# Two attention layers and their FFNs on one core: an order of its own for every auxiliary step, rotation in one layer, the norms on another engine

## The chip, the cores and the metric

The kernel runs on one core of a Trainium2 chip. The metric is the device time of one execution in microseconds. Six units of the core matter: TensorE (PE, with its weight loads PEld), VectorE (DVE), ScalarE (ACT), GpSimd (POOL), SyncE (SP), which only issues DMAs here, and the DMA engines.

## What is computed

Eight sequences of 512 rows and 128 features go through two layers. A layer is a causal attention with 16 heads of 8 features and a gated FFN, each behind a norm and with a residual sum. Only the second attention rotates its queries and keys. The reference, cut to that:

```python
def attn_a(x, WQ, WK, WV, WO):
    Q, K, V = (jnp.einsum('bsd,hkd->bhsk', x, W) for W in (WQ, WK, WV))
    scores = jnp.einsum('bhqd,bhkd->bhqk', Q, K) / math.sqrt(d_k)
    probs = jax.nn.softmax(jnp.where(causal, scores, -jnp.inf), axis=-1)
    return jnp.einsum('bhsv,hdv->bsd', jnp.einsum('bhqk,bhkv->bhqv', probs, V), WO)
# attn_b: the same with q = rope(q), k = rope(k) and scores / sqrt(128)
def ffn(x, W_r, W_k, W_v, mu_r, mu_k):          # x_prev: x one row earlier
    xr, xk = mu_r * x + (1 - mu_r) * x_prev, mu_k * x + (1 - mu_k) * x_prev
    return sigmoid(xr @ W_r.T) * (jnp.square(relu(xk @ W_k.T)) @ W_v.T)
x = x + attn_a(norm(x)); x = x + ffn(norm(x))
x = x + attn_b(norm(x)); x = x + ffn(norm(x))
```

## The kernel before

A unit is one sequence in one layer; there are 16, of which 0 to 7 are layer 0. Every engine runs its own instruction stream, all of them written by the same loop: bodies u = -2 to 17, in each body four slots s = 0 to 3, in each slot twelve steps i. The engines meet through semaphores alone; nothing else sets the order. What stands in a stream at a step is what `body(u)` of that engine writes there.

**The attention of a unit** is done for four groups g of four heads. Pass 1 (`pass1`, PE) makes scores with queries in rows; `row_max` (DVE) reduces each to its row maximum, `split_max` (POOL) splits the maxima into three bf16 parts, `max_t` (PE transposes, ACT copies) turns them, and `put_max` (SP, four DMAs) puts them beside the operand `aug`. Pass 2 (`pass2`, PE) makes scores with keys in rows, with the maximum already taken off; `exps` (ACT) makes the probabilities `probs`; `mask` (POOL) clears what lies above the diagonal; `times_v` (PE) multiplies by v into `pv`. In body u pass 1 works on group s of unit u, pass 2 on the group two slots behind, `times_v` on the one three slots behind. `P1_LIST` and `P2_LIST` say which query (or key) tile and heads a step takes; head j lies in rows 0 or 64 of `aug`, by j % 2. Pass 1 writes a ring of three banks `p1`, pass 2 one of three banks `p2`, so PE can be at most three steps ahead of DVE and of ACT.

**The rest of a unit** is eleven kinds of rounds through one PSUM bank, `shared`: PE fills it, another engine empties it, and the next round waits for that. `ROUNDS` says at which slot and step PE does which round, and for which unit (u-2 to u+2): `xn_t` (transposes of the normalised input), `qproj`, `kproj`, `vproj`, `max_t`, `onat` and `attn_t` (transposes of the attention's output), `oproj`, `fx_t` (transposes for the FFN), `fk`, `fr`, `fv` (its products). ACT and DVE empty the bank at the same step.

**The norms:** `first_stats`, `stats` and `mean_var` on DVE, `inv_std` on POOL (variance plus epsilon, power -0.5, negated mean, bias), `normalise` on ACT, in four pieces of 128 columns.

**Queries and keys** pass through `qk`, `rotate_cos` (DVE, 128x512 a side), `swap` (SP), `rotate` (POOL, two instructions of 128x1024), then `cast_part` (ACT) and `rest` (POOL) split them into three bf16 `parts`; `send_terms` (SP, six DMAs) writes them out and `fetch_terms` reads them back into `aug`. This is done for all units but unit 0, since the table holds a plain scale for layer 0. **v** is copied by ACT into `v_nat` and by POOL (`place_v`) into the operand `v_aug`.

SP issues its DMAs in the order of its `body`, and waits at each for what that one needs:

```python
fetch_terms(u, 1); put_max(u - 1, 3); send_terms(u + 1); fetch_terms(u, 2); put_max(u, 0)
fetch_terms(u, 3); put_max(u, 1); swap(u + 2); fetch_terms(u + 1, 0); put_max(u, 2)
```

## Time and profile before

| what | us |
|---|---|
| median of 3 runs (lowest, highest) | 823.18 (822.27, 826.36) |
| the profiled execution | 821.57 |
| its span | 819.6 |
| PE busy, share of the span | 679.3, 83% |
| DVE busy | 543.9, 66% |
| ACT busy | 547.0, 67% |
| POOL busy | 466.9, 57% |
| mean granted clock of PE | 0.925 of 2.4 GHz |

All rows below come from the profiled execution. Its own time lies 0.2% below the median of the runs. Busy shares are means over the whole span; what a stretch waits for is seen in a timeline of that stretch. In a timeline row the bracket holds the idle time of that engine just before the instruction, and what ended it. Consecutive instructions of an engine overlap by some hundredths of a us, so a row's duration is a little more than the distance to the next.

### The profile page before, as it was taken

Reading aid. Unit: us, or ns where it says so; the run is one execution under the profiler, and the core shown is the slowest. Engines: PE = TensorE matmul, PEld = TensorE weight load, DVE = VectorE, ACT = ScalarE, POOL = GpSimd, SP = SyncE. Lnnn points to the kernel's source line nnn. Section 1 sums busy time; section 2 is a strip of 40 time slices with the busy share of each in tenths; the row PEclk is TensorE's granted clock in tenths of the full one; section 3 lists DMA queues with packets and bytes.
Section 4 is the critical chain, followed back from the end, with each engine's and each line's share of the span. In section 5 each row is a group of like instructions: output and inputs, shape, how many; then the busy total and the mean of one; then the engine's idle time right before and its main releaser. Section 6 shows DMA issues by size and latency. Waiting matters only on the chain.

```text
span 819.6 us, 17146 instructions
## 1 busy us (share of the span) xinstructions
PE 679.3 (83%) x5440; PEld 291.6 (36%) x5440; DVE 543.9 (66%) x2446; ACT 547.0 (67%) x1185; POOL 466.9 (57%) x844
## 2 busy tenths in 40 slices
PE   2359798889898888889898888889898888989864
PEld 0113233434343333434343333434333333434233
DVE  3266777775868587676868587676768676777220
ACT  2326778676777677676777678676777777777711
POOL 3263856483857567483857567483856657444321
PEclk9999998999989899999999899999989998989885
DMA  6352323222232323222232323222232323110200
GB/s 189 98 140 67 119 71 113 65 63 78 67 118 67 98 67 116 62 58 88 67 117 67 98 66 118 61 59 86 67 117 67 98 66 108 51 41 23 79 13 13
DMA packets 53498, 66.06 MB, mean 81 GB/s; under 512 B 5280, under 2 KB 38944, under 8 KB 53280
## 3 DMA queue, kind: packets, MB, share of 16 engines
q1 hardware_dynamic: 53408, 64.97, 28.1%
q8 instruction: 43, 0.70, 0.4%
q14 instruction: 47, 0.39, 0.2%
HBM read 29.03 MB, written 27.26 MB: 69 GB/s over the span
## 4 chain that ended last, share of the span: by engine, by line
PE 60%; POOL 12%; DVE 8%; issue 8%; ACT 7%; DMA 2%; SPq 2%; POOLq 0%; ACTq 0%; DVEq 0%
PE pv L377 17%; PE p L347 10%; PE p L363 6%; PE shared L405 5%; PE shared L449 4%; PE shared L457 3%; DVE spill L628 3%; POOL rstd L813 2%; PE shared L436 2%; PE shared L416 2%; POOL probs L792 2%; PE shared L442 2%; PE shared L464 2%; ACT probs L496 2%; DVE bn L641 2%
## 5 line engine op out<-in xcount | busy, mean ns | idle before, releaser
L628 DVE CUSTOM_DVE_ANT_0 spill<-p,causal 128x128 bf16<-128x128 f32 (+3 forms) x1024 | 444.9, 485 | 175.0 <-PE p L347 171.9
L496 ACT ACTIVATE probs<-p 128x512 f32<-128x512 f32 (+2 forms) x768 | 373.5, 528 | 72.8 <-PE p L363 69.7
L792 POOL TENSOR_SCALAR_AFFINE_SELECT probs<-probs 128x512 f32<-128x512 f32 x256 | 165.8, 656 | 245.0 <-ACT probs L496 222.3
L347 PE MATMUL p<-aug 48*128 48x128 bf16 (+3 forms) x1024 | 244.2, 320 | 37.7 <-DVE rmax L628 28.4
L363 PE MATMUL p<-aug 51*128 51x512 bf16 (+3 forms) x1024 | 232.0, 317 | 12.5 <-ACT probs L496 10.1
L377 PE MATMUL pv<-probs,v_aug 128*32 128x512 f32 (+3 forms) x2048 | 209.4, 484 | 0.0
L347 PEld LDWEIGHTS p<-aug 48*128 48x128 bf16 x1024 | 72.6, 96 | 238.6 <-DVE rmax L628 134.4
L628 DVE DVE_READ_ACCUMULATOR2_ANT rmax<- 128x1 f32 x1024 | 84.5, 83 | 0.1
L363 PEld LDWEIGHTS p<-aug 51*128 51x128 bf16 x1024 | 69.5, 95 | 34.5 <-ACT probs L496 24.9
L377 PEld LDWEIGHTS pv<-probs,v_aug 128*32 128x32 f32 x2048 | 41.6, 111 | 60.6 <-issue 51.0
L557 ACT ACTIVATE xn<-x_mid,nbias,rstd 128x128 f32<-128x128 f32 x64 | 31.2, 493 | 35.4 <-POOL nbias L817 31.8
L405 PE MATMUL shared<-xn_t,w_all 128*128 128x512 f32 x64 | 41.3, 731 | 14.1 <-DVE gated L702 10.9
L519 ACT COPY qk<-shared 128x512 f32<-128x512 f32 x32 | 18.7, 585 | 44.9 <-PE shared L405 44.9
L416 PE MATMUL shared<-ident_b,nmax_p 128*12 128x128 bf16 x256 | 25.4, 223 | 23.8 <-ACT attn_t L533 16.7
L828 POOL TENSOR_TENSOR qk_rest<-qk_sw,rope 128x1024 f32<-128x1024 f32 x15 | 35.4, 2357 | 16.2 <-DMA qk_sw<-qk 16.2
L841 POOL TENSOR_TENSOR qk_rest<-qk_rot,parts 128x512 f32<-128x512 f32 x32 | 36.9, 1157 | 12.9 <-ACT parts L571 12.9
L529 ACT COPY nmax_t<-shared 12x512 bf16<-12x512 bf16 x64 | 36.1, 563 | 8.6 <-PE shared L416 8.6
L694 DVE TENSOR_TENSOR qk_rot<-qk,rope 128x512 f32<-128x512 f32 x32 | 22.1, 691 | 26.7 <-ACT qk L519 26.7
L557 ACT ACTIVATE xn<-x_sb,nbias,rstd 128x128 f32<-128x128 f32 x64 | 30.2, 484 | 10.1 <-POOL nbias L817 8.4
L843 POOL TENSOR_TENSOR parts<-qk_rest,parts 128x512 bf16<-128x512 f32 x32 | 37.0, 1157 | 0.0
L832 POOL TENSOR_TENSOR qk_rot<-qk_rot,qk_rest 128x1024 f32<-128x1024 f32 x15 | 35.4, 2359 | 2.2 <-POOL qk_rest L828 0.2
L457 PE MATMUL shared<-w_mix,fx 128*128 128x128 f32 x256 | 34.6, 291 | 0.8 <-ACT k_relu L542 0.7
(71 smaller groups left out, 698.0 us busy)
## 6 DMA issues: line engine op xcount, KB each, us to landing
aug<-terms SPq DMA_DIRECT2D x128, 192.0 KB, 3.8
terms<-parts SPq DMA_DIRECT2D x32, 384.0 KB, 3.2
terms<-parts SPq DMA_DIRECT2D x32, 256.0 KB, 3.2
qk_sw<-qk SPq DMA_DIRECT2D x30, 256.0 KB, 3.6
terms<-parts SPq DMA_DIRECT2D x32, 128.0 KB, 3.3
aug<-nmax_t SPq DMA_DIRECT2D x256, 3.0 KB
x_sb<-in_x SPq DMA_DIRECT2D x8, 256.0 KB, 5.7
out<-x_sb SPq DMA_DIRECT2D x8, 256.0 KB, 3.0
```

Source lines behind the costliest of these rows:

```text
L347: last = pe.matmul(out[:, n_, :], aug[row:row + TERM_ROWS, 0, pair, qt * P:(qt + 1) * P], aug[row:row + TERM_ROWS, 1, pair, 0:length], sta ...
L363: last = pe.matmul(p2[:, i % RING, m * width:(m + 1) * width], aug[row:row + AUG_ROWS, 1, pair, kt * P:(kt + 1) * P], aug[row:row + AUG_RO ...
L377: last = pe.matmul(pv[OW * j:OW * (j + 1), kt * P:SEQ], v_aug[:, kt, g // 2, g % 2, j, :], probs[g % 2][:, j, P_OFF[kt]:P_OFF[kt] + SEQ - ...
L405: last = pe.matmul(shared[:, :], weight(v, w), xn_t[v % 2][:, :], start=True, stop=True)
L416: last = pe.transpose(shared_b[0:4 * PARTS, tile_t(t)], nmax_p[:, t, :, :, :].rearrange("p a b k -> p (a b k)"), ident_b[:, :])
L457: last = pe.matmul(shared[:, tile_t(t)], fx[:, at:at + P], w_mix[:, 0, old, :], start=(old == 0), stop=(old == 1))
L496: act.activation(dst, src, ACT.Exp).then_inc(exp_done, 1)
L557: act.activation(xn[which][:, t * P:(t + 1) * P], x[:, t * P:(t + 1) * P], ACT.Identity, scale=rstd[which][:, t:t + 1], bias=nbias[which][ ...
L628: last = dve.tensor_tensor_reduce(out=spill[:, g % 2, GH * P * (qt * (qt + 1) // 2) + j * length:GH * P * (qt * (qt + 1) // 2) + (j + 1) * ...
L792: pool.affine_select(out=blk, in_=blk, compare_op=ALU.is_ge, fill=0.0, base=0, pattern=[[0, GH], [1, P]], channel_multiplier=-1).then_inc( ...
L841: pool.tensor_tensor(qk_rest[:, half], qk_rot[:, half], parts[:, 0, side, :], ALU.subtract).then_inc(rest0, 1)
L843: pool.tensor_tensor(parts[:, 2, side, :], qk_rest[:, half], parts[:, 1, side, :], ALU.subtract).then_inc(part2, 1)
```

## The change

Nothing of what is computed changes. Five things do:

- Every auxiliary step has a place of its own on each engine: ACT, DVE, POOL and PE no longer share one step in `ROUNDS`, and the bodies are tables of `if s == ...: if i == ...:`. Most rounds move. `attn_t` goes from step 2 of slot 0 to 6, `oproj` from 5 to 10, the second norm's statistics from slot 0 to slot 1, `fx_t` from step 3 of slot 1 to 9, `fk` from 8 to 11, `fr` to slot 2, `kproj` to slot 3, `vproj` to slot 0 of its own unit's body. A body -3 comes ahead, for statistics alone.
- Queries and keys are rotated in layer 1 alone. In layer 0 ACT's copy from the bank applies the scale and writes `qk_rot` directly.
- `normalise` runs on POOL, in one instruction with mean and inverse deviation; negated mean and bias are gone.
- ACT copies v straight into `v_aug`, in two instructions; `v_aug` is held twice, by the unit's parity; `v_nat` and `place_v` are gone.
- Pass 1 takes query tile 3 first and tile 0 last. On SP `send_terms` stands after `fetch_terms(u, 3)`, and `swap` last.

```diff
-P1_LIST = [(0, [0, 2]), (0, [1, 3]), (1, [0, 2]), (1, [1, 3])] + [(2, [j]) for j in range(4)] + [(3, [j]) for j in range(4)]
+P1_LIST = [(3, [j]) for j in range(4)] + [(2, [j]) for j in range(4)] + [(1, [0, 2]), (1, [1, 3]), (0, [0, 2]), (0, [1, 3])]
...
 ROUNDS = [
-    [(2, "attn_t", -2, 0), (4, "max_t", -1, 3), (5, "oproj", -2, 0)],
+    [(3, "vproj", 0, 0), (4, "max_t", -1, 3), (6, "attn_t", -2, 0), (10, "oproj", -2, 0)],
...
 def turned(v):
-    return v > 0
+    return v >= BATCH
+def turns(v):
+    return max(v - BATCH, 0)
...
+        def v_operand(v, kt, g, j):
+            return v_aug[:, v % 2, kt * BANKS + g // 2, j, :, :].rearrange("p s c -> p (s c)")[:, HW * (g % 2):HW * (g % 2) + OW]
...
                 fetch_terms(u, 1)
                 put_max(u - 1, 3)
-                send_terms(u + 1)
                 fetch_terms(u, 2)
                 put_max(u, 0)
                 fetch_terms(u, 3)
+                send_terms(u + 1)
                 put_max(u, 1)
-                swap(u + 2)
                 fetch_terms(u + 1, 0)
                 put_max(u, 2)
+                swap(u + 2)
...
+                if g == 0 and kt == 0:
+                    pe.wait_ge(taken["vproj"], v + 1)
...
+                    if turned(v):
...
+                        act.copy(qk[:, half], shared[:, :]).then_inc(taken[name], 1)
+                    else:
+                        act.wait_ge(part0, v * 2)
+                        act.wait_ge(rest0, v * 2)
+                        act.wait_ge(made[name], due(act, v + 1))
+                        act.activation(qk_rot[:, half], shared[:, :], ACT.Identity,
+                                       scale=1.0 if side else DH ** -0.5).then_inc(taken[name], 1)
+                elif name == "vproj":
+                    act.wait_ge(pv_full, due(act, (v - 1) * GROUPS))
...
+                    for side in range(2):
+                        last = act.copy(v_aug[:, v % 2, :, :, 2 * side, 0:DH], src[:, :, side, :, :])
...
-                        if (s, i) in ((0, 10), (0, 11), (1, 0), (1, 1)):
-                            normalise(u - 2, 1, x_mid, (i + 2) % STEPS)
...
-                pool.tensor_tensor(nmean[which][:, :], zero_t[:, :], mv[which][:, :, 0], ALU.subtract).then_inc(ln_nmean[which], 1)
...
+            def normalise(v, which, x, t):
+                if not active(v):
+                    return
+                if t == 0:
+                    pool.wait_ge(ln_rstd[which], due(pool, v + 1))
+                    pool.wait_ge(made["xn_t" if which == 0 else "fx_t"], due(pool, v))
+                pool.tensor_scalar(xn[which][:, t * P:(t + 1) * P], x[:, t * P:(t + 1) * P], mv[which][:, t, 0:1],
+                                   rstd[which][:, t:t + 1], ALU.subtract, ALU.mult).then_inc(ln_done[which], 1)
...
+                            if i == 10:
+                                mask(u - 1, 2, 1)
+                                rotate(u + 1, 1)
+                                rotate(u + 1, 2)
```

Three places in the instruction streams, as they stand now. On PE, the first steps of slot 0 in a steady body, before (L347 is pass 1, L363 pass 2, L377 `times_v`, L430 `attn_t`):

```order
L347 MATMUL p<-aug 128x128 x2
L363 MATMUL p<-aug 128x512
L347 MATMUL p<-aug 128x128 x2
L363 MATMUL p<-aug 128x512
L347 MATMUL p<-aug 128x256 x2
L363 MATMUL p<-aug 128x512
L377 MATMUL pv<-probs,v_aug 32x512 x4
L430 MATMUL shared<-ident,attn 128x128 x4
```

And in the changed kernel (L346, L362, L378; L411 is `vproj`):

```order
L346 MATMUL p<-aug 128x512
L362 MATMUL p<-aug 128x512
L346 MATMUL p<-aug 128x512
L362 MATMUL p<-aug 128x512
L378 MATMUL pv<-probs,v_aug 32x512 x4
L346 MATMUL p<-aug 128x512
L362 MATMUL p<-aug 128x512
L346 MATMUL p<-aug 128x512
L362 MATMUL p<-aug 128x512
L411 MATMUL shared<-w_all,xn_t 128x128 x4
```

Both passes now have the same width in a step, `pv` comes one step earlier, and another round stands there.

On ACT, from the end of slot 0 into slot 1, before (L496 exps, L557 `normalise`, L504 `out_copy`, L538 the copy of `fx_t`):

```order
L496 ACTIVATE probs<-p 128x2x128
L557 ACTIVATE xn<-x_mid,nbias,rstd 128x128
L504 COPY o_t<-pv 128x512
L496 ACTIVATE probs<-p 128x2x128
L557 ACTIVATE xn<-x_mid,nbias,rstd 128x128
L496 ACTIVATE probs<-p 128x512
L557 ACTIVATE xn<-x_mid,nbias,rstd 128x128
L496 ACTIVATE probs<-p 128x512
L557 ACTIVATE xn<-x_mid,nbias,rstd 128x128
L496 ACTIVATE probs<-p 128x512 x2
L538 COPY fx<-shared 128x512
```

And in the changed kernel (L531 exps, L539 `out_copy`, L606 and L609 `cast_part`, L548 the copy of `xn_t`, L575 that of `max_t`, L584 that of `fx_t`):

```order
L539 COPY o_t<-pv 128x512
L531 ACTIVATE probs<-p 128x2x128
L531 ACTIVATE probs<-p 128x512 x2
L606 CAST parts<-qk_rot 128x512 x2
L531 ACTIVATE probs<-p 128x512
L548 COPY xn_t<-shared 128x512
L531 ACTIVATE probs<-p 128x512
L531 ACTIVATE probs<-p 128x384
L575 COPY nmax_t<-shared 12x512
L531 ACTIVATE probs<-p 128x384 x3
L531 ACTIVATE probs<-p 128x2x256
L584 COPY fx<-shared 128x512
```

The normalisations are gone from ACT; both casts of `qk_rot` stand together after two exps of slot 1, ahead of the copies of `xn_t` and `max_t`, and the copy of `fx_t` comes nine steps into the slot.

On POOL, around the rotation of a layer 1 unit, before (L851 `add_ffn`, L792 `mask`, L828 and L832 `rotate`, L766 to L783 `split_max`):

```order
L851 TENSOR_TENSOR x_sb<-gated,x_mid 128x512
L792 AFFINE_SELECT probs<-probs 128x4x128
L828 TENSOR_TENSOR qk_rest<-qk_sw,rope 128x1024
L832 TENSOR_TENSOR qk_rot<-qk_rot,qk_rest 128x1024
L792 AFFINE_SELECT probs<-probs 128x4x128 x3
L766 CAST nmax_p<-rmax 128x16
```

And in the changed kernel (L867 and L869 `inv_std`, L878 `normalise`, L858 `mask`, L895 and L899 `rotate`, L832 the first of `split_max`):

```order
L867 TENSOR_TENSOR ve<-mv,eps_t 128x4
L869 TENSOR_TENSOR rstd<-ve,mhalf 128x4
L878 TENSOR_SCALAR xn<-x_sb,mv,rstd 128x128 x4
L858 AFFINE_SELECT probs<-probs 128x4x128
L895 TENSOR_TENSOR qk_rest<-qk_sw,rope 128x1024
L899 TENSOR_TENSOR qk_rot<-qk_rot,qk_rest 128x1024
L858 AFFINE_SELECT probs<-probs 128x4x128
L832 CAST nmax_p<-rmax 128x16
```

The rotation moves from slot 3 to the end of slot 0, behind the new norm of the input; one mask and then `split_max` follow it, where three masks stood between.

## Rows read from the trace of the kernel before

**Rows 1.** The page, part 1: busy time, share of the span, instructions

```profile
PE 679.3 (83%) x5440; PEld 291.6 (36%) x5440; DVE 543.9 (66%) x2446; ACT 547.0 (67%) x1185; POOL 466.9 (57%) x844
```

**Rows 2.** Chain that ended last, `fr` in bodies 2 and 14: start, us

```profile
145.09 2.00 PE shared L457 x16
...
700.77 1.98 PE shared L457 x16
```

**Rows 3.** Windows of one body in layers 0 and 1; last: PEclk, DMA, GB/s

```profile
329.20:375.40 46.20, 40.56 (x340) 17.50 (x338) 33.59 (x152) 33.85 (x74) 29.12 (x52) 0.93 0.30 82
...
606.40:652.60 46.20, 40.36 (x343) 17.75 (x342) 33.89 (x154) 34.47 (x77) 29.15 (x52) 0.96 0.29 82
```

**Rows 4.** Timeline of PE, slot 0 of a body: start, us, instruction, [idle before]

```profile
354.78 0.66 PE L430 MATMUL shared<-ident,attn 128*128 128x128 f32 x4
...
357.18 0.38 PE L416 MATMUL shared<-ident_b,nmax_p 128*12 128x128 bf16 x4 [1.24 <-ACT attn_t L533]
```

**Rows 5.** Timelines of DVE, POOL and ACT in the same slot

```profile
359.74 0.69 DVE L682 TENSOR_TENSOR x_mid<-shared,x_sb 128x512 f32<-128x512 f32 x1 [1.31 <-PE shared L436]
...
363.00 0.20 POOL L811 TENSOR_TENSOR ve<-mv,eps_t 128x4 f32<-128x4 f32 x1 [1.38 <-DVE mv L649]
...
364.91 0.49 ACT L557 ACTIVATE xn<-x_mid,nbias,rstd 128x128 f32<-128x128 f32 x1 [1.96 <-POOL nbias L817]
```

**Rows 6.** Windows of 2 us: PE, PEld, DVE, ACT, POOL busy, PEclk

```profile
362.00:364.00 2.00, 1.13 (x14) 0.39 (x14) 1.97 (x13) 0.79 (x2) 0.93 (x2) 1.00 0.00 0
...
366.00:368.00 2.00, 1.79 (x9) 0.30 (x9) 0.80 (x6) 2.00 (x6) 1.77 (x6) 0.50 0.52 178
```

**Rows 7.** Timeline of PE, one step of slot 3

```profile
344.89 0.28 PE L347 MATMUL p<-aug 48*128 48x256 bf16 x1
344.90 0.39 PE L363 MATMUL p<-aug 51*128 51x512 bf16 x1
...
345.21 1.06 PE L377 MATMUL pv<-probs,v_aug 128*32 128x512 f32 x8
346.21 0.28 PE L347 MATMUL p<-aug 48*128 48x256 bf16 x1
```

**Rows 8.** Groups by line and shape: count, busy us, mean ns, idle before

```profile
L792 POOL TENSOR_SCALAR_AFFINE_SELECT probs<-probs 128x512 f32<-128x512 f32 x256 | 165.8, 656 | 245.0 <-ACT probs L496 222.3 <-DVE rmax L628 20.7
...
L841 POOL TENSOR_TENSOR qk_rest<-qk_rot,parts 128x512 f32<-128x512 f32 x32 | 36.9, 1157 | 12.9 <-ACT parts L571 12.9
L832 POOL TENSOR_TENSOR qk_rot<-qk_rot,qk_rest 128x1024 f32<-128x1024 f32 x15 | 35.4, 2359 | 2.2 <-POOL qk_rest L828 0.2
...
L813 POOL TENSOR_TENSOR rstd<-ve,mhalf 128x4 f32<-128x4 f32 x32 | 32.5, 1017 | 2.5
...
L766 POOL COPY v_aug<-v_nat 128x128 f32<-128x128 f32 x64 | 18.5, 288 | 0.3 <-issue 0.2
```

**Rows 9.** Timelines of DVE and POOL, a mask beside `rotate_cos`

```profile
344.46 0.69 DVE L694 TENSOR_TENSOR qk_rot<-qk,rope 128x512 f32<-128x512 f32 x1
...
344.61 1.03 POOL L792 TENSOR_SCALAR_AFFINE_SELECT probs<-probs 128x512 f32<-128x512 f32 x1 [1.59 <-DVE rmax L628]
```

**Rows 10.** SP's timeline, six issues; chain, copy of `max_t` to pass 2

```profile
366.06 3.86 SPq L277 DMA_DIRECT2D terms<-parts  x6
...
97.69 0.47 ACT nmax_t L529
...
102.08 0.61 PE p L363 x2
```

**Rows 11.** The head: timelines of SP and PE, last row from the chain

```profile
26.89 3.86 SPq L277 DMA_DIRECT2D terms<-parts  x6
39.17 2.61 SPq L287 DMA_DIRECT2D aug<-terms  x4
...
44.69 0.82 PE L347 MATMUL p<-aug 48*128 48x128 bf16 x6 [4.75 <-DMA aug<-terms]
...
63.00 0.61 PE p L363 x2
```

More of the change, by code:

```diff
@@ L128, in build @@
         rstd = [sb(f"rstd{i}", [P, TILES]) for i in range(2)]
-        nmean = [sb(f"nmean{i}", [P, TILES]) for i in range(2)]
-        nbias = [sb(f"nbias{i}", [P, TILES]) for i in range(2)]
         xn = [sb(f"xn{i}", [P, SEQ]) for i in range(2)]
@@ L391, in shared_round @@
                     return
-                before = bank_before(u, s, step)
+                before = bank_before(u, s, step, name)
                 if name == "xn_t":
@@ L547, in take @@
                     act.activation(gate[:, :], shared[:, :], ACT.Tanh, scale=0.5).then_inc(taken[name], 1)
-            def normalise(v, which, x, t):
-                if not active(v):
-                    return
-                if t == 0:
-                    act.wait_ge(ln_rstd[which], due(act, v + 1))
-                    act.wait_ge(ln_bias[which], due(act, v + 1))
-                    act.wait_ge(made["xn_t" if which == 0 else "fx_t"], due(act, v))
-                act.activation(xn[which][:, t * P:(t + 1) * P], x[:, t * P:(t + 1) * P], ACT.Identity,
-                               scale=rstd[which][:, t:t + 1], bias=nbias[which][:, t:t + 1]).then_inc(ln_done[which], 1)
             def cast_part(v, k, side):
@@ L589, in body @@
-                        if (s, i) == (0, 1):
-                            cast_part(u + 1, 0, 1)
-                        if s == 0 and i in (5, 7):
-                            cast_part(u + 1, 1, i // 2 - 2)
-                        if s == 1 and 4 <= i < 4 + TILES and active(u + 2):
-                            normalise(u + 2, 0, x_at(u + 2), i - 4)
+                        if s == 0:
+                            if i == 3:
+                                take(u, "vproj", 0)
+                            if i == 4:
+                                take(u - 1, "max_t", 3)
+                            if i == 6:
+                                take(u - 2, "attn_t", 0)
+                            if i == 10:
+                                out_copy(u - 1, 1)
@@ new lines, in body @@
+                        if s == 1:
+                            if i == 1:
+                                cast_part(u + 1, 0, 0)
+                                cast_part(u + 1, 0, 1)
+                            if i == 2:
+                                take(u + 2, "xn_t", 0)
+                            if i == 4:
+                                take(u, "max_t", 0)
+                            if i == 8:
+                                take(u - 2, "fx_t", 0)
+                                cast_part(u + 1, 1, 0)
+                            if i == 10:
+                                cast_part(u + 1, 1, 1)
@@ new lines, in body @@
+                        if s == 2:
+                            if i == 0:
+                                take(u - 2, "fk", 0)
+                            if i == 2:
+                                take(u - 2, "fr", 0)
+                            if i == 4:
+                                take(u, "max_t", 1)
+                            if i == 10:
+                                out_copy(u - 1, 3)
+                            if i == 11:
+                                take(u + 2, "qproj", 0)
@@ L596, in _ @@
+                        if s == 3:
+                            if i == 4:
+                                take(u, "max_t", 2)
+                            if i == 10:
+                                take(u + 2, "kproj", 0)
             run(act, body)
@@ L710, in body @@
                         row_max(u, s, i)
-                        for step, name, dv, k in ROUNDS[s]:
-                            if step == i and name == "onat":
-                                divide(u + dv, k)
-                        if s == 3 and i in (0, 1):
-                            rotate_cos(u + 2, i)
-                        if s == 0 and i == 5:
-                            add_attn(u - 2)
-                        if s == 0 and i in (6, 7) and active(u - 2):
-                            if i == 6:
-                                dve.wait_ge(taken["oproj"], due(dve, (u - 2) + 1))
-                            stats(u - 2, 1, x_mid, 2 * i - 12)
-                            stats(u - 2, 1, x_mid, 2 * i - 11)
```

245 lines of the change are left out of this document (156 added, 89 removed).

## The prediction

> **What bounds the kernel now.** I read the page's busy times first, then windows of one body, then the timelines of all engines over that body. The page has TensorE (PE) busy 83% of the span, VectorE (DVE) and ScalarE (ACT) about two thirds, GpSimd (POOL) 57% [rows 1]. So PE is the engine to look at, and the reader should ask what keeps it from being full.
>
> A body is one turn of the loop over units. The same matmul group (`fr`) starts at 145.09 us in body 2 and at 700.77 in body 14 [rows 2]: twelve bodies in 555.7 us, 46.3 us each, of the 821.57 us of the profiled execution. Two windows of a body's length, one in each layer, show PE busy 40.4 to 40.6 us at a mean granted clock of 0.93 and 0.96, DVE and ACT about 34, POOL 29 [rows 3]. A clock of 0.945 means that 11% of the body, 5.1 us, runs at 1.2 GHz in place of 2.4; that costs 2.5 us. So a body is 37.9 us of PE work at full clock, 2.5 us lost to the clock and 5.8 us of waits.
>
> Most of the waits lie at one place, the end of the body's slot 0. Unit u-2's output projection, residual add, second norm and first FFN transposes stand there within some ten steps. PE waits 1.24 us before `max_t`, because the ACT copy of `attn_t` comes late [rows 4]; DVE stands 1.31 us before the residual add; POOL 1.38 us for the variance; ACT, all its exps queued behind, 1.96 us for `nbias` [rows 5]. The rings of three banks between the engines cannot cover that: PE is busy 1.13 us of 2 at 362 to 364, and the clock is down at 0.50 from 366 to 368 [rows 6]. I count 3.5 us of PE's idle time in this chain, beside the 2.5 us of clock that follow it; the other 2.3 us are small waits for the shared bank.
>
> **The change part by part.** *Pass 1 from tile 3 down.* Pass 1 and pass 2 use opposite row halves of PE, and the trace shows them side by side: 512 columns of pass 2 start 0.01 us after two times 256 of pass 1, and the next instruction starts 0.32 us after both [rows 7]. So a step costs its wider partner. Before, steps 10 and 11 pair 512 columns with 256; now widths are equal in every step, and the sum of the wider ones falls from 5632 to 5120 columns a slot. 512 columns are 0.21 us at 2.4 GHz (0.32 by the row with its switch), four slots: 0.85 us a body, PE work 37.05. DVE gets its long reductions first, beside the longest `pv` group (1.06 us [rows 7]), and its short ones where the late projections stand; its sum is unchanged.
>
> *The norm chain spread out.* `attn_t` goes to step 6 of slot 0, `oproj` to 10, the add to step 1 of slot 1, `fx_t` to step 9, `fk` to 11, and ACT no longer stands in it except to copy. That removes the 3.5 us. What is late next: before, the add's start to POOL's first variance instruction was 3.26 us [rows 5], with two reductions and the statistics in between; that stays. Then `rstd` (1.02 us [rows 8]) and its neighbour, 1.3 us, then four normalisations on POOL. Their price is not in the trace. Nearest rows: a one-input POOL copy of the same 128x128 takes 0.29, a two-input subtract of 128x512 1.16, a quarter of it is 0.29 and 0.45 with a fixed part; the far end is `rstd`, 1.02 us for four elements [rows 8]. I take 0.33, nearest to the copy, with 0.29 to 0.45 for the range: 1.3 us (1.2 to 1.8). With the add 1.6 us into slot 1, `fx_t` is ready at 7.4 us (7.3 to 7.9). PE reaches it after ten pairs of at most 0.32 (3.0), a `pv` group (2.5 times its widest quarter, whose 1.06 us are 1.00 from start to start: 2.6) and two rounds of transposes (0.66 and 0.38 [rows 4], 0.95 with their overlap): 6.55 us. So PE waits 0.7 to 1.3 us there, I take 0.9, and 0.45 more before `fk` for ACT's copy, since only two short steps stand between.
>
> One row speaks against POOL: beside DVE's `rotate_cos`, which reads two operands from SBUF, a mask took 1.03 us [rows 9], where the mean of all 256 is 0.66 [rows 8]. The Trainium skill (GPSIMD Engine Reference, section Key points) says that POOL shares its SBUF interfaces with VectorE and contends with instructions of two SBUF inputs, and that VectorE is the faster one for elementwise work; the row agrees on the first. If every normalisation met such a neighbour, its 0.33 us would be 0.52, a chain of four 0.8 us longer, and the sum, by the 22 chains counted in the last rival below, 17 us higher, 756. I do not take it: the neighbours here are mostly reductions with one operand in PSUM, and layer 0 loses its `rotate_cos`.
>
> *ACT and POOL work.* ACT loses eight normalisations of 0.49 us [rows 5], 3.9 us a body, and gains a second copy for `v`, at most 0.6; POOL gains eight of 0.33 and loses `place_v`, `nmean`, `nbias` (2.0 us) and, in layer 0, two rotations of 2.36 us [rows 8]. Neither bounds a body, so this is worth nothing but the waits above.
>
> *Rotation in layer 1.* There both rotations (4.7 us) stand behind the mask at step 10 of slot 0, with `split_max` behind them on POOL and `cast_part` waiting on ACT at step 1 of slot 1. That mask needs exp 7 of slot 0. By sums like the one above `attn_t` leaves PE 6.4 us into the slot, ACT's copy and exp 7 end at 7.4, and PE's slot lasts 9.1; mask (0.66) and rotations end 12.9 us in, 3.8 us into slot 1. ACT then still has two casts, an exp and the `xn_t` copy, 2.1 us, before PE's `max_t`, which is due at 3.9: PE waits 2.0 us, and 0.4 again at `fx_t`.
>
> *The queue of SP.* `send_terms` now stands ahead of group 1's `put_max`. Its six issues take 3.86 us [rows 10]; from the ACT copy's end to the pass 2 that waits, `put_max` takes 3.9 us [rows 10] (98.16 to 102.08). After the norm POOL has four `rest` steps (1.16) and two masks (0.66) to do, so `parts` is complete at 13.4 us of slot 1, which lasts 11.0: 2.4 us into slot 2. The queue is free at 6.3, `max_t` is copied at 6.2, pass 2 is fed at 10.2, and slot 2 lasts 10.5: no cost, with 0.3 us to spare. Each us later costs one us a body.
>
> *Small waits.* `fv` to `qproj`, `out_copy` to `onat` have two more steps each; I leave 1.0 of the 2.3 us.
>
> Sum of a body: layer 0, 37.05 + 1.0 + 0.9 + 0.45 = 39.4, and half of the clock's 2.5 us (the pause is shorter): 40.7. Layer 1, 37.05 + 1.0 + 2.0 + 0.4 + 0.45 = 40.9, and three quarters of it: 42.8. Of the twelve bodies four have no rotation, eight have: 4 x 40.7 + 8 x 42.8 = 505.2 against 555.7, a gain of 50.
>
> *Head.* Unit 0's terms are issued at 26.89 us, but their fetch waits behind unit 1's `swap` until 39.17, pass 1 starts at 44.69, `put_max` stands behind unit 1's terms, which wait for that unit's rotation, and pass 2 starts at 63.00 [rows 11]. Without rotation and with terms later in SP's order, unit 0's terms go out about 24, are fetched at 31 and pass 1 starts about 36.5 by the same 5.5 us; two groups of 6.7 us on DVE bring pass 2 to about 50: 13 us. The slots from there to body 2 hold another rotation in the chain and gain like the rest: 84 us become 70, 14 us. *Tail.* After body 14 two shorter bodies gain 3 each, the last norm 1: 7 us.
>
> 821.6 - 50 - 27 - 7 = 737.6 for a profiled run; the median of the runs of before, 823.18, is 0.2% above its profiled one, so I add 1.6: **739**.
>
> **The rivals.** *The waits move and the clock stays* (23%): every body keeps its 2.5 us at 1.2 GHz and 1.5 us more of waits than I count. For it: in rows 6 the clock fell after pauses of no more than 1.3 us each. Layer 0 43.4, layer 1 44.9, a gain of 23, head 22, tail 3: 775. *Nothing but PE's work* (12%): POOL's price is low and the clock holds: 39.0 and 40.4 a body, a gain of 76, head 29, tail 8: 710. *SP's order is the bound* (7%): `parts` comes at 4.5 instead of 2.4, pass 2 waits 1.8 us in 13 bodies: 762. *POOL's normalisation is dear* (8%): each us of its price above 0.33 costs 4 us in each body's chain and 4 more ahead of layer 1's rotations, 4 x (14 + 8) + 12 in head and tail = 100 us. From 1.17 us each the kernel is slower than before; at 1.3 it takes 836. Against it: the only row that dear for its size is `pow`.
>
> **How the numbers follow.** The forecast has 50%. A measurement of this kernel can tell 0.5%, 4 us, from no change. All cases but the last are faster; of the last, 5% lie beyond 827, 3% about the old time. So faster 0.92, same 0.03, slower 0.05. The range 707 to 781 takes in forecast, clock and SP cases and most of the good one.
>
> **What would show it.** After: body period near 41 and 43 by the starts of `fr`; granted clock per body above 0.95; PE's longest waits before `fx_t` (on POOL) and, in layer 1, before `max_t` (on ACT's `xn_t`); first pass 2 near 50 us; POOL's `xn` about 0.33 us. I am wrong if POOL's `xn` takes over 0.6 us, if pass 2 waits for `aug<-nmax_t`, or if the clock falls in every body.

## The result: 3.4% faster, where 10% was forecast

The changed kernel takes 794.12 us (median of 4 runs, 791.70 to 796.37), the kernel before 822.72 in the same session: 0.966 of the time, 95% interval 0.9625 to 0.9692. The forecast was 739 us, with a range of 707 to 781. So the direction was right, and the time lies 55 us above the forecast and 13 above the range.

The profiled execution of the changed kernel took 794.6 us, 27.0 less than that of before (821.57). The prediction had spread its gain over four places. Measured at the same places:

| place | forecast gain, us | measured gain, us |
|---|---|---|
| twelve bodies, `fr` of body 2 to `fr` of body 14 | 50 | 10.4 |
| start to first pass 2 | 13 | 9.2 |
| first pass 2 to body 2, and after body 14 | 14 + 7 | 7.4 |

By the profiled executions 57 us are missing (794.6 against 737.6), and forty of them in the bodies, so that is where to look first.

### The profile page after: what moved, and what is told of

Same layout as the page of the kernel before. It is cut to its first block, busy times and chain, and to the rows that moved or that the text cites. A ratio compares the mean times of both kernels' runs of the same rounds, so it can differ in the third digit from the quotient of the medians.

```text
span 792.7 us, 16852 instructions
## 1 busy us (share of the span) xinstructions
PE 669.7 (84%) x5440; PEld 286.7 (36%) x5440; DVE 530.9 (67%) x2427; ACT 498.5 (63%) x1073; POOL 504.1 (64%) x829
## 4 chain that ended last, share of the span: by engine, by line
PE 47%; POOL 20%; DVE 17%; issue 8%; ACT 4%; SPq 2%; DMA 2%; POOLq 0%; ACTq 0%; DVEq 0%
PE pv L378 11%; DVE spill L683 10%; POOL xn L878 9%; PE p L346 9%; PE shared L450 7%; PE shared L458 4%; PE p L362 4%; PE shared L406 3%; POOL rstd L869 3%; POOL qk_rest L895 2%; PE shared L443 2%; POOL probs L858 2%; PE shared L465 2%; SPq L298 2%; DVE bn L698 1%
## 5 line engine op out<-in xcount | busy, mean ns | idle before, releaser
L683 DVE CUSTOM_DVE_ANT_0 spill<-p,causal 128x512 bf16<-128x512 f32 (+3 forms) x1024 | 444.3, 486 | 196.1 <-PE p L346 155.7
L531 ACT ACTIVATE probs<-p 128x512 f32<-128x512 f32 (+2 forms) x768 | 364.0, 524 | 92.1 <-PE p L362 91.6
L346 PE MATMUL p<-aug 48*128 48x512 bf16 (+3 forms) x1024 | 244.1, 326 | 20.4 <-DVE rmax L683 9.8
L362 PE MATMUL p<-aug 51*128 51x512 bf16 (+3 forms) x1024 | 232.0, 321 | 5.4 <-DMA aug<-nmax_t 4.9
L858 POOL TENSOR_SCALAR_AFFINE_SELECT probs<-probs 128x512 f32<-128x512 f32 x256 | 162.4, 640 | 108.1 <-ACT probs L531 107.6
L378 PE MATMUL pv<-probs,v_aug 128*32 128x512 f32 (+3 forms) x2048 | 199.4, 463 | 0.0
L346 PEld LDWEIGHTS p<-aug 48*128 48x128 bf16 x1024 | 73.0, 98 | 206.8 <-DVE rmax L683 117.5
L362 PEld LDWEIGHTS p<-aug 51*128 51x128 bf16 x1024 | 70.2, 97 | 19.9 <-DMA aug<-nmax_t 11.3
L378 PEld LDWEIGHTS pv<-probs,v_aug 128*32 128x32 f32 x2048 | 41.4, 111 | 77.8 <-issue 65.3
L450 PE MATMUL shared<-fx,w_mix 128*128 128x512 f32 x64 | 58.0, 1060 | 6.3 <-ACT fx L584 6.3
L878 POOL TENSOR_SCALAR xn<-x_sb,mv,rstd 128x128 f32<-128x128 f32 x64 | 53.9, 853 | 1.7
L918 POOL TENSOR_TENSOR x_sb<-gated,x_mid 128x512 f32<-128x512 f32 x16 | 20.4, 1275 | 50.3 <-DVE gated L759 50.3
L878 POOL TENSOR_SCALAR xn<-x_mid,mv,rstd 128x128 f32<-128x128 f32 x64 | 50.3, 797 | 1.7
L575 ACT COPY nmax_t<-shared 12x512 bf16<-12x512 bf16 x64 | 36.4, 569 | 8.1 <-PE shared L417 7.9
L584 ACT COPY fx<-shared 128x512 f32<-128x512 f32 x16 | 9.4, 588 | 50.1 <-PE shared L443 50.1
L417 PEld LDWEIGHTS shared<-ident_b,nmax_p 128*12 128x12 bf16 x256 | 16.6, 89 | 62.2 <-POOL nmax_p L849 35.4
L606 ACT CAST parts<-qk_rot 128x512 bf16<-128x512 f32 x32 | 18.2, 620 | 32.9 <-POOL qk_rot L899 32.9
L443 PE MATMUL shared<-ident,xn 128*128 128x128 f32 x64 | 15.6, 388 | 27.3 <-POOL xn L878 27.3
```

The lines of the kernel that those rows point to most:

```text
L346: last = pe.matmul(out[:, n_, :], aug[row:row + TERM_ROWS, 0, pair, qt * P:(qt + 1) * P], aug[row:row + TERM_ROWS, 1, pair, 0:length], sta ...
L362: last = pe.matmul(p2[:, i % RING, m * width:(m + 1) * width], aug[row:row + AUG_ROWS, 1, pair, kt * P:(kt + 1) * P], aug[row:row + AUG_RO ...
L378: last = pe.matmul(pv[OW * j:OW * (j + 1), kt * P:SEQ], v_operand(v, kt, g, j), probs[g % 2][:, j, P_OFF[kt]:P_OFF[kt] + SEQ - kt * P], st ...
L417: last = pe.transpose(shared_b[0:4 * PARTS, tile_t(t)], nmax_p[:, t, :, :, :].rearrange("p a b k -> p (a b k)"), ident_b[:, :])
L450: last = pe.matmul(shared[:, :], w_mix[:, 1, old, :], fx[:, 1 - old:1 - old + SEQ], start=(old == 0), stop=(old == 1))
L531: act.activation(dst, src, ACT.Exp).then_inc(exp_done, 1)
```

## The profile after

The page's busy times, against [rows 1]:

```profile
PE 669.7 (84%) x5440; PEld 286.7 (36%) x5440; DVE 530.9 (67%) x2427; ACT 498.5 (63%) x1073; POOL 504.1 (64%) x829
```

POOL rose from 57% to 64% of a shorter span; ACT's busy time fell by 48.5 us. The starts of `fr` in bodies 2 and 14, against [rows 2], stand 545.3 us apart (555.7 before):

```profile
132.99 1.98 PE shared L458 x16
...
678.26 2.00 PE shared L458 x16
```

Windows of one whole body, the first in layer 1, the second in layer 0, in the columns of [rows 3] (time, then busy time of PE, PEld, DVE, ACT, POOL; then PEclk):

```profile
302.76:350.27 47.51, 41.84 (x341) 17.81 (x341) 33.43 (x153) 31.16 (x68) 33.99 (x53) 0.86 0.29 81
218.29:259.76 41.47, 38.38 (x343) 17.02 (x341) 32.16 (x151) 30.84 (x68) 28.19 (x49) 0.96 0.25 75
```

Layer 0's body takes 41.5 us, and the four of that layer 42.4 on average (forecast 40.7). Layer 1's takes 47.5, and the eight 46.9 on average (forecast 42.8), more than the 46.3 before the change. Its mean clock is down at 0.86: two times 14% of it, 13 us, run at 1.2 GHz, which costs half of that, 6.7 us, where the prediction had 1.9.

The groups of POOL's normalisation, new in this kernel (count, busy us, mean ns):

```profile
L878 POOL TENSOR_SCALAR xn<-x_sb,mv,rstd 128x128 f32<-128x128 f32 x64 | 53.9, 853 | 1.7
L878 POOL TENSOR_SCALAR xn<-x_mid,mv,rstd 128x128 f32<-128x128 f32 x64 | 50.3, 797 | 1.7
```

One costs 0.80 to 0.85 us; the prediction took 0.33, from a range that began at a copy's 0.288 [rows 8] and ended at 0.45.

The timelines of POOL, DVE, ACT and PE in one layer 1 body show what the four of them do (start, length, instruction, idle time before and its releaser):

```profile
325.80 3.66 POOL L878 TENSOR_SCALAR xn<-x_sb,mv,rstd 128x128 f32<-128x128 f32 x4
...
326.72 0.69 DVE L751 TENSOR_TENSOR qk_rot<-qk,rope 128x512 f32<-128x512 f32 x1
...
329.43 0.64 POOL L858 TENSOR_SCALAR_AFFINE_SELECT probs<-probs 128x512 f32<-128x512 f32 x1
330.04 2.37 POOL L895 TENSOR_TENSOR qk_rest<-qk_sw,rope 128x1024 f32<-128x1024 f32 x1
332.57 2.35 POOL L899 TENSOR_TENSOR qk_rot<-qk_rot,qk_rest 128x1024 f32<-128x1024 f32 x1 [0.17 <-POOL qk_rest L895]
...
335.01 1.14 ACT L606 CAST parts<-qk_rot 128x512 bf16<-128x512 f32 x2 [4.40 <-POOL qk_rot L899]
336.55 0.57 ACT L548 COPY xn_t<-shared 128x512 f32<-128x512 f32 x1
...
337.26 0.59 PE L417 MATMUL shared<-ident_b,nmax_p 128*12 128x128 bf16 x4 [3.99 <-ACT xn_t L548]
```

Read it from the bottom. PE stands 3.99 us before `max_t`, because ACT's `xn_t` copy is late; ACT stood 4.40 us before its cast, because POOL's second rotation is late; POOL was busy from 325.80 on, with four normalisations that end at 329.43 in place of about 327.1, and a mask and both rotations behind them. Beside DVE's `rotate_cos`, which starts within them, the four take 3.66 us; in layer 0, where there is none, they take 3.14. The windows around the pause:

```profile
331.00:335.00 4.00, 1.86 (x16) 0.67 (x14) 3.18 (x15) 0.00 (x0) 3.83 (x3) 1.00 0.10 26
335.00:339.00 4.00, 1.74 (x16) 0.66 (x16) 0.68 (x3) 3.99 (x9) 3.59 (x9) 0.55 0.01 2
339.00:343.00 4.00, 3.75 (x36) 1.73 (x30) 2.31 (x12) 1.35 (x4) 4.00 (x6) 0.50 0.03 7
```

PE is busy 1.86 of the 4 us from 331 to 335 and stands until 337.26. Within that pause the granted clock falls to 0.50 (1.2 GHz), and from 339 to 343 it is still there, although PE is busy 3.75 of 4 us. In layer 0 there is no rotation, and the same price shows only ahead of `fx_t`:

```profile
249.83 3.14 POOL L878 TENSOR_SCALAR xn<-x_mid,mv,rstd 128x128 f32<-128x128 f32 x4
...
253.02 0.73 PE L443 MATMUL shared<-ident,xn 128*128 128x128 f32 x4 [2.55 <-POOL xn L878]
```

That wait is 2.55 us; the prediction had 0.9 with its own price. The head, against [rows 11] (first pass 1 at 44.69, first pass 2 at 63.00):

```profile
36.40 1.03 PE L346 MATMUL p<-aug 48*128 48x512 bf16 x3 [8.37 <-DMA aug<-terms]
...
53.76 0.61 PE L362 MATMUL p<-aug 51*128 51x512 bf16 x2 [0.56 <-DMA aug<-nmax_t]
```

Pass 1 starts where the prediction put it (36.5), pass 2 some 4 us later than its 50: from the one to the other 17.4 us pass, where the sum had 13.4.

## Experiments: is it the price of the normalisation?

My theory from the traces: POOL's normalisation is dear, 0.8 us in place of 0.33, once in the `fx_t` chain and once ahead of layer 1's rotations, and the clock follows the longer pauses. The rivals: the rotations are late for another reason; ACT's cast stands in the wrong place in its queue; the price comes from DVE's work beside it and not from the instruction; the other terms of the sum were wrong too.

**r1_price**: cheaper forms of the same instruction, in the same place.

```
 if which == 0:
-    tensor_scalar(xn, x, mean, rstd, subtract, mult)
+    tensor_scalar(xn, x, 0.0, 1.0, subtract, mult)
 else:
-    tensor_scalar(xn, x, mean, rstd, subtract, mult)
+    tensor_scalar(xn, x, rstd, None, mult)
```

> The changed kernel, with the normalisation on POOL in two cheaper forms: the input's norm with two immediate numbers in place of mean and inverse deviation, the FFN's norm with one multiplication by the inverse deviation alone (the outputs are not the reference's). Theory P (the price of POOL's normalisation is what the forecast missed, and the operands read per partition make it): the form with immediates falls from 0.85 to about 0.3 us, the one-operand form from 0.80 to about 0.5; PE's wait before fx_t falls from 2.55 to about 1.4 us, the period of a layer 0 body from 42.4 to about 41. Rival (any tensor_scalar on POOL costs 0.8 us): both forms stay at 0.8, nothing moves.

It took 772.6 us (one execution), and POOL's groups were only a little cheaper:

```profile
L879 POOL TENSOR_SCALAR xn<-x_sb 128x128 f32<-128x128 f32 x64 | 41.5, 671 | 1.5
L882 POOL TENSOR_SCALAR xn<-x_mid,rstd 128x128 f32<-128x128 f32 x64 | 37.9, 608 | 1.6
```

Without any per-row operand, or with one operation alone, it still costs 0.6 us, which neither expectation had. PE's wait before `fx_t` fell from 2.55 to 1.78 us, and the time by 21 us for 0.19 us of price: the price is on the path, and most of it is not the operands.

**r2_dve**: both normalisations on DVE, whose four take 1.12 us in the head.

```
-pool.tensor_scalar(xn[which]..., mv[which][:, t, 0:1], rstd[which][:, t:t + 1], subtract, mult)
+dve.tensor_scalar(xn[which]..., mv[which][:, t, 0:1], rstd[which][:, t:t + 1], subtract, mult)
```

> The changed kernel with both normalisations on DVE, after row_max 8 of slot 0 and row_max 6 of slot 1; all else as it is. Theory P: 0.28 us each, PE's wait before fx_t falls from 2.55 to about 0.6 us, layer 0 bodies from 42.4 to 40, and in layer 1, since the rotations start 3.6 us earlier on POOL, the pause before max_t from 4.0 to under 1 us and bodies from 47.3 to about 42.5: 745 us. Rival R (the place of the rotations and of the casts behind them makes the pause in layer 1, whatever the norm costs): layer 1 bodies stay above 46, about 780 us. Rival D (DVE, which gets 2.3 us more a body, becomes the bound): PE waits for row maxima, no gain, 790 or more.

811.29 us, 17 slower than the changed kernel. The timeline of DVE and POOL in this kernel's head, and then in a layer 1 body, says why:

```profile
8.93 1.12 DVE L716 TENSOR_SCALAR xn<-x_sb,mv,rstd 128x128 f32<-128x128 f32 x4 [1.52 <-POOL rstd L894]
...
336.49 5.42 DVE L716 TENSOR_SCALAR xn<-x_sb,mv,rstd 128x128 f32<-128x128 f32 x4
...
336.35 2.35 POOL L905 TENSOR_TENSOR qk_rest<-qk_sw,rope 128x1024 f32<-128x1024 f32 x1
338.87 2.37 POOL L909 TENSOR_TENSOR qk_rot<-qk_rot,qk_rest 128x1024 f32<-128x1024 f32 x1 [0.17 <-POOL qk_rest L905]
```

In the head the four take 1.12 us; started 0.14 us after a POOL rotation they take 5.42, until 0.67 us after the second rotation has ended. The mean over the kernel is 0.82 us, so this experiment did not make the price smaller, and it took DVE's time on top. It says nothing against the theory, but it did not test it as I had meant.

**r3_norot**: no rotation in either layer (that part is left out).

```
 def turned(v):
-    return v >= BATCH
+    return False
```

> The changed kernel with no rotation at all: layer 1 is treated as layer 0 (its swap, rotate_cos, rotate and their waits are left out, so the outputs are not the reference's). Both theories: layer 1 bodies fall from 47.3 to those of layer 0, 42.4, so the time falls by about 8 x 4.9 = 39 us to 755. If layer 1 bodies stay above 44, something other than the rotation makes them long.

755.0 us, as expected. Bodies of both layers then take 42.2 us on average. So layer 1's rotations cost 39 us in the changed kernel. That it is their place behind the normalisations is an inference at this point; **r10_act** below bears it out.

**r4_castlate**: ACT's two casts of `qk_rot` behind `xn_t` and `max_t`, at step 5 of slot 1.

```
-if i == 1:
-    cast_part(u + 1, 0, 0)
-    cast_part(u + 1, 0, 1)
 ...
+if i == 5:
+    cast_part(u + 1, 0, 0)
+    cast_part(u + 1, 0, 1)
```

> The changed kernel with ACT's two casts of qk_rot moved from step 1 of slot 1 to step 5, behind the copies of xn_t and max_t. Theory R1 (ACT, standing at the cast for POOL's rotation, makes the pause): the pause before max_t in layer 1 falls from 4.0 us to under 1, bodies from 47.3 to about 43, 765 us. Rival R2 (POOL itself is late: split_max stands behind the rotations and ends 0.7 us before the time at which max_t starts now): the pause falls by 0.7 us alone, bodies to 46, 785 us.

802.58 us, 8 slower. In its profile the twelve bodies are 6 us shorter (539.2), but body 2 comes 11 us later (144.0 against 132.9), so the loss lies in the start and, with 3 us, the end. PE's wait for `max_t` is down from 3.99 to 2.7 us and has a new releaser, POOL, in the list of waits (total us, times, longest):

```profile
PE shared L417 <- POOL nmax_p L849: 22.6, 9, 2.7
```

POOL's `split_max`, which `max_t` reads, stands behind the same rotations. The cast was the last link of the chain, not its cause.

**r10_act**: the normalisations back on ACT, everything else of the change kept.

```
-pool.tensor_scalar(xn[which]..., mv[which][:, t, 0:1], rstd[which][:, t:t + 1], subtract, mult)
+act.activation(xn[which]..., x..., Identity, scale=rstd[which][:, t:t + 1], bias=nbias[which][:, t:t + 1])
```

> The changed kernel with both normalisations back on ACT (the input norm after exp 9 of slot 0, the second norm after exp 6 of slot 1), and nmean and nbias back on POOL. Everything else stays. If POOL's price in both chains is what was missing from the forecast, layer 1's rotations start some 3.3 us earlier and the fx_t wait of 2.55 us falls below 1 us: bodies near 40.8 (layer 0) and 43 (layer 1), 752 us (745 to 760). Rival: ACT's eight activations of about 0.49 us, with the exps queued behind them, hold pass 2's banks as they did before the change, and the gain is halved: 770 to 780. If POOL's price was not the cause: 790 or more.

750.88 us (749.45 to 752.32), 0.9136 of before [0.9103, 0.9168]: one term undone gives back 43 us of the missing 55. ACT had the room: in the changed kernel it is idle 4.40 us before its cast and 50.1 us in all before its copies of `fx_t`. The `fr` starts, and PE's wait before `max_t` in one layer 1 body:

```profile
134.45 1.98 PE shared L463 x16
...
458.69 0.38 PE L422 MATMUL shared<-ident_b,nmax_p 128*12 128x128 bf16 x4 [1.53 <-ACT xn_t L553]
...
637.88 2.00 PE shared L463 x16
```

Twelve bodies in 503.4 us; the prediction's sum was 505.2. Layer 1's bodies take 42.2 us, 0.8 more than layer 0's 41.4: of the 39 us that the rotations cost, some 7 are left.

**r14_form**: is it the place or the form? Four plain copies in place of the second norm, and one tensor_scalar of 128x512 for the first.

```
 if which:
+    tensor_copy(xn[1][:, t-th 128], x[:, t-th 128])
 elif t == 0:
+    tensor_scalar(xn[0][:, :], x[:, :], 0.0, 1.0, subtract, mult)      # 128x512
```

> Price by form, outputs not the reference's: in the changed kernel POOL's input norm is one tensor_scalar of 128x512 with two immediates in place of four of 128x128, and the second norm four copies of 128x128 (no mean, no scale) in the same place. If the place and its neighbours make POOL's norm dear, the copies take 0.5 us or more; if it is the form of the instruction, they take 0.29 as in the kernel before. If a tensor_scalar's price is per element, the one of 128x512 takes four times 0.64, 2.5 us; if most of it is fixed, 1.0 to 1.4. With cheap forms in both places the time should be near 750, as with the norms on ACT.

```profile
L881 POOL TENSOR_SCALAR xn<-x_sb 128x512 f32<-128x512 f32 x16 | 30.9, 1929 | 2.4 <-issue 0.2
L832 POOL COPY xn<-x_mid 128x128 f32<-128x128 f32 x64 | 16.1, 296 | 1.0
```

A copy in the second norm's place, beside the same neighbours, takes 0.296 us, as in [rows 8]: so there it is the form and not the neighbours. (In the first norm's place, in layer 1, a neighbour adds something: the 3.66 us against 3.14 above.) From 128 to 512 columns the tensor_scalar with two constants goes from 0.671 us (r1) to 1.929, 3.3 ns a column and some 0.25 us beside. The kernel took 737.85 us (one execution): with POOL's norms at 0.48 and 0.30 us for each 128x128, near the 0.33 of the prediction, the time is the predicted one. That it meets it so closely is in part luck: layer 0's bodies take 38.7 us (forecast 40.7), layer 1's 43.1 (42.8), and other terms of the sum were wrong as well.

**r15_tt**: the whole normalisation on POOL, in the form that the trace of before had a price for: two tensor_tensor of 128x512 with broadcast operands.

```
+tensor_tensor(xn, x, mean broadcast to 4x128, subtract)
+wait
+tensor_tensor(xn, xn, rstd broadcast to 4x128, mult)
```

> The changed kernel, POOL's normalisation in another form: for each unit a subtract and a multiply of 128x512 by broadcast operands, as two tensor_tensor, in place of four tensor_scalar of 128x128; the result is the reference's. By rows of the kernel before a tensor_tensor of this size takes 1.16 us, with the step between them 2.4 us a unit against 3.2 to 3.6. By the prediction's 100 us for each us of price of one normalisation (0.81 to 0.60): 774 (768 to 780). Rival: the broadcast operand is dear (1.5 us or more each): 790 or more.

```profile
L885 POOL TENSOR_TENSOR xn<-xn,rstd 128x512 f32<-128x512 f32 x32 | 35.5, 1108 | 4.6
L882 POOL TENSOR_TENSOR xn<-x_sb,mv 128x512 f32<-128x512 f32 x16 | 16.7, 1045 | 1.3
```

764.81 us; the subtract takes 1.045 us and the multiply 1.108, 0.54 us for each 128x128. Broadcast operands cost nothing extra: a plain one takes 1.157 [rows 8].

The four kernels with the norm on POOL in one form or another, against the prediction's own rule (739 us at 0.33, and 100 us for each us above; the price is the mean of both norms):

| kernel | price, us | rule, us | measured, us |
|---|---|---|---|
| r14_form | 0.39 | 745 | 737.9 |
| r15_tt | 0.54 | 760 | 764.8 |
| r1_price | 0.64 | 770 | 772.6 |
| the changed kernel | 0.825 | 788.5 | 794.1 |

The slope is 56.2 us for 0.435 us, 129 us for each us. (r1 and r14 leave out work of the norm, as said with their expectations. The start adds some us of its own: in r1's profile body 2 comes at 138.1 us, in the changed kernel's at 132.9.) The price is shown to be the cause of most of the miss.

## Experiments: the other parts of the change, and what is left

**r6_before_p1** and **r12_act_p1undo** take the order of pass 1 by itself: reversed in the kernel before, and put back in the kernel with the norms on ACT.

```
-P1_LIST = [(0, ...), (1, ...), (2, ...), (3, ...)]
+P1_LIST = [(3, ...), (2, ...), (1, ...), (0, ...)]
```

> The kernel before with one edit: pass 1's list reversed (query tile 3 first). The prediction priced the pairing at 0.85 us of PE work a body, 13 us in 15 bodies: about 810. Rival: the order of DVE's reductions moves the wait for max_t or the norm chain, which end last there, and nothing is gained, or some is lost: 820 to 830.

> The changed kernel with both normalisations on ACT (750.88 us) and pass 1's list put back (query tile 0 first). The prediction priced the pairing of equal widths at 0.85 us of PE work a body, which the kernel before did not give when its list alone was reversed (820.74 against 822.0). If the pairing pays once the norm chain no longer sets the end: 764 (13 us more), with PE busy longer by as much. If DVE's order hides it here too: 748 to 754. Rival: DVE's short reductions first make pass 1's last steps late, 770 or more.

Reversed in the kernel before: 820.74 us, ratio 0.9978 [0.9951, 1.0004], no change that can be told. Put back: 752.73 against 750.88. The pairing that I had priced at 13 us is worth about 2, if anything. Windows of ten us in the middle of a layer 0 body, the first with equal widths (r10_act), the second with the old list (r12_act_p1undo), point at a reason:

```profile
268.78:278.78 10.00, 10.00 (x94) 4.24 (x96) 9.93 (x44) 7.78 (x17) 4.57 (x11) 1.00 0.16 41
```

```profile
226.43:236.43 10.00, 10.00 (x95) 3.94 (x94) 9.47 (x43) 8.20 (x18) 4.57 (x11) 1.00 0.19 49
```

In such a stretch DVE is as full as PE (9.93 of 10 us), so columns saved on PE find no room. The mean of a body (32 of 41 us) had hidden that. Over the whole kernel PE is busy 650.3 us in r10_act and 654.3 in r12_act_p1undo, and its waits for `rmax` add up to 9.8 and 4.1 us: equal widths save 4 us of PE's time, not 13, and as much comes back as waits for DVE. Why the rest of the 13 us never was PE's work is not shown.

**r7_before_norot0**: layer 0 without rotation in the kernel before.

> The kernel before with one edit: layer 0's units are not rotated (no table multiply, no swap, no rotation for them; the result stays the reference's). The prediction had layer 0 2.1 us a body below layer 1 for that in the changed kernel's order, and 10 us in the head; if the old order hides the rotations in its slot 3 (pass 1 of the next unit is far behind), only the head gains: 810 to 815. If POOL's and DVE's time counts there: 800 or less.

813.44 us, 0.9883 [0.9833, 0.9933]. Twelve bodies take 556.5 us there, 555.7 with the rotation: in the old order the rotations were hidden, and only the head gains.

**r11_act_cast**: with the norms on ACT, the casts at step 3 of slot 1.

> The kernel of the run before this one in the list (normalisations on ACT), and the two casts of qk_rot moved from step 1 to step 3 of slot 1 on ACT, behind the xn_t copy. With rotations ending some 3 us earlier the cast no longer waits long, so the place should matter by less than 1 us a body: within 8 us of that kernel. If the cast still stands ahead of xn_t's copy there by over 1 us, this one is faster by 8 x 1 us or more.

764.98 us, 14 slower than r10_act and outside both expectations: by the starts of `fr` half of it in the head (141.11 against 134.45 us in body 2), half in the twelve bodies (509.8 us). From the first pass 2 to body 2 the granted clock is 0.90 on average, 0.96 in r10_act. In layer 1 PE's wait before `max_t` is down from 1.53 to 0.9 us, and that before `fx_t`, 0.35 to 0.79 in r10_act, is up at 1.46. Why the later casts cost so much was not followed further.

**r13_act_rot** and **r16_act_rot_cos**: with the norms on ACT, both rotations ahead of the mask at step 10 of slot 0; in r16 also DVE's cosine multiply from step 7 to step 4.

```
 # POOL, slot 0, step 10
-mask(u - 1, 2, 1); rotate(u + 1, 1); rotate(u + 1, 2)
+rotate(u + 1, 1); rotate(u + 1, 2); mask(u - 1, 2, 1)
 # r16 alone, DVE, slot 0
-if i == 7: rotate_cos(u + 1, 1)
+if i == 4: mean_var(u + 2, 0); rotate_cos(u + 1, 1)
```

> The changed kernel with both normalisations on ACT, and both of POOL's rotations put ahead of the mask that stood before them at step 10 of slot 0, so that they start some 1.4 us earlier. If PE's remaining wait before layer 1's max_t (1.5 us in each of eight bodies, by ACT's xn_t copy behind the cast that waits for the rotation) and the half-clock stretch that follows it come from the end of the rotations, layer 1's bodies lose 1.3 us of wait and up to 2 us of clock: 735 us (728 to 742). If another thing ends just as late (split_max, or the late mask that then holds the pv group): 745 to 752, with the wait under another name.

r13 took 769.02 us, 18 slower instead of 16 faster. In its timelines:

```profile
457.35 2.36 POOL L912 TENSOR_TENSOR qk_rest<-qk_sw,rope 128x1024 f32<-128x1024 f32 x1
...
457.64 2.62 DVE L779 TENSOR_TENSOR qk_rot<-qk,rope 128x512 f32<-128x512 f32 x1
```

DVE's cosine multiply, 0.69 us elsewhere, starts 0.29 us after POOL's rotation and ends 0.55 us after it: DVE is held for the whole of it, and with it the reductions that free pass 1's banks (PE's waits on `rmax` rose from 9.8 us in r10_act to 22.7).

> The kernel with both normalisations on ACT and the rotations ahead of the mask (769.02 us), and DVE's cosine multiply of the same unit moved from step 7 to step 4 of slot 0, so that it ends before POOL's rotation starts. If that multiply, which took up to 2.6 us beside the rotation and 0.69 elsewhere, made that kernel slow, its mean goes back to 0.69 and the earlier rotations pay: 735 to 742. If the late mask behind the rotations, or the queue on POOL, was the cause: 760 or more. If the rotations' place is worth nothing: 748 to 753.

Out of the way, the multiply is back at 0.67 us and the kernel at 752.82: the collision was the 18 us. But the earlier rotations alone gain nothing; PE's wait of 1.53 us before `max_t` falls to 0.39 or less, and that before `fx_t` grows from between 0.35 and 0.79 us to between 1.3 and 1.5. One wait had covered the other.

**r17_act_stats** and **r18_all**: the statistics of the second norm directly behind the residual add, mean and variance one step earlier; r18 has this and r16's edits.

```
 if i == 1:
     add_attn(u - 2)
+    stats(u - 2, 1, x_mid, 0..3)
 if i == 2:
-    stats(u - 2, 1, x_mid, 0..3)
-if i == 3:
     mean_var(u - 2, 1)
```

> The kernel with both normalisations on ACT (750.88 us), and DVE's statistics of the second norm one step earlier (behind the residual add, ahead of that step's next reductions), mean and variance at step 2. The variance then comes 1.2 us earlier, and PE's wait for fx_t (1.5 us in layer 0, 0.35 in layer 1) falls by about that, with part of the clock's pause behind it: 8 x 1.2 + 8 x 0.35 = 12 us, and up to 8 more by the clock: 735 (730 to 742). Rival: the four statistics (0.87 us) ahead of two reductions hold pass 1's ring, and nothing is gained: 748 to 755.

> Both together: normalisations on ACT, rotations ahead of the mask with the cosine multiply out of their way, and the second norm's statistics one step earlier. If the two gains stand at different waits they add up: 720 to 728. If one covers the other: 735 to 742.

r17_act_stats takes 736.68 us, 0.8945 of before [0.892, 0.8971], as expected: in layer 0 PE's wait before `fx_t` is down from 1.52 to 0.79 us, and its bodies take 39.3 us (41.4 in r10_act). r18_all takes 730.92 us, 0.8873 [0.8832, 0.8914], a little above its expected 720 to 728. Both beat both kernels; r18_all is 8% faster than the changed kernel. A layer 0 body of r18_all, and a layer 1 body:

```profile
249.58:288.87 39.29, 37.59 (x343) 16.71 (x341) 32.50 (x151) 33.47 (x76) 23.16 (x47) 1.00 0.28 83
...
329.65:370.11 40.46, 37.80 (x342) 16.78 (x341) 33.45 (x153) 33.63 (x76) 27.84 (x49) 1.00 0.34 94
```

The clock is full in both. Several of layer 1's bodies still take 42 to 43 us, with the clock down after a wait of 1.3 us before `fx_t`.

## Why the prediction was wrong, by its own steps

- *What bounds the kernel* was right: waits at the end of slot 0 and the clock that follows them. r10, r15 and r17, which shortened them, gained; r4 and r16, where one wait gave way to the next, did not.
- *The norm chain spread out* is the step that failed, in one term: the price of POOL's normalisation, 0.33 us taken, 0.80 to 0.85 measured. The prediction had two rows to choose from, the copy and the quarter of a tensor_tensor, and named `rstd` as the far end, but cut its own range at 0.45. By its own rule the far end, 1.02 us, is 808 us; a range that kept it would have held the result. What the runs showed in its place: PE waits 2.55 us before `fx_t` in layer 0 (0.9 in the sum) and 3.99 before `max_t` in layer 1 (2.0), and with the norms off POOL 43 of the 55 us come back (r10). Its own sign of being wrong, `xn` over 0.6 us, came true. The rival *POOL's normalisation is dear* gave the mechanism, the two places and, within 6 us, the time; with 8% it was held far too unlikely, because a price that no row showed was treated as nearly known.
- The sentence on neighbours (contention would make 0.33 into 0.52) asked the wrong question. The four took 3.13 us in the head too, and r14's copies in the second norm's place kept their 0.296. It was the form; beside `rotate_cos` in layer 1 the neighbour added 0.52 us to a chain of four, where the sentence had 0.8.
- *Rotation in layer 1*: the mechanism was right, POOL's rotations behind the masks and norms and ACT's cast waiting; 2.0 us were forecast and 3.99 measured. The sum let exp 7 set the start of the mask ahead of the rotations and left the four norms out; in the trace that mask starts when the norms end, without idle time before it. The clock behind that pause cost 6.7 us, where the prediction had assumed three quarters of the old 2.5. With the norms off POOL (r10_act) the wait is 1.53 us and the twelve bodies 503.4 us, against 505.2 in the sum.
- *Pass 1 from tile 3 down*: 13 us forecast over the whole run, about 2 measured (r6, r12). That the sum of r10's bodies still came out is in part luck: this term was too large and others were too pessimistic, such as the wait before `max_t` (1.53 us for 2.0).
- *The queue of SP* at no cost: right but for 4.9 us, which PE waited in all for `aug<-nmax_t`, eight times.
- *Head and tail*: pass 1's start was right within 0.1 us; pass 2 came 4 us late, and from there to body 2 and after body 14 the gain was 7 of 21 us. (The 84 us of that stretch before were 82.1 by the prediction's own rows, 63.00 to 145.09.) r10_act, too, lies 12 us above the forecast while its bodies agree with it, so these terms were mis-sized by themselves, not by POOL's price alone. I had let bodies that still run partly empty gain like full ones; that this is the reason was not tried, and the cause stays open.

## What to carry to other kernels

When a step moves to another engine and no row shows that instruction there, keep the far rows as the ends of the range, and multiply by how often it stands on the path: here each tenth of a us was worth 10 to 13 us. Look for the form that has a row (r15's tensor_tensor) before a form that has none. Read the fill of an engine in stretches of a few us, not over a body: the columns saved on PE, priced at 13 us, were worth about 2 here, with DVE full beside it. And when two chains end at nearly the same time, shorten both before judging either.

## What the runs showed of the hardware

On POOL, a tensor_scalar of 128x128 in f32 took 0.80 to 0.85 us with two per-row operands, 0.67 with two constants and 0.61 with one operation, while a copy of the same shape took 0.296 and two tensor_tensor of 128x512 came to 0.54 for each 128x128.

A DVE instruction with two SBUF inputs, or a tensor_scalar on DVE, ended only after POOL's tensor_tensor beside it (0.69 us became 2.62; four in 1.12 us became 5.42). DVE's reductions from PSUM beside the same rotations, in r10_act, kept their 0.42 us. [rows 9] were the same thing from the other side: the mask there began during DVE's multiply and took 1.03 us; and four normalisations on POOL took 3.66 us in place of 3.14 across one 0.69 us multiply. The Trainium skill (SBUF — State Buffer, section SBUF: two separate sides) says that the port pair that VectorE and GpSimd share is an exclusive lock, held for the whole instruction by whichever starts first, while the other blocks fully. The trace agrees: of the 2.62 us 2.07 are the rest of POOL's 2.36, and 0.55 follow its end.
